# Mixed attention on one Trainium2 core: queries and keys projected once, by halves of the heads' channels, with scores as two products of 32 rows a head

**Trace summary.** One profiled execution on the slowest core, in us unless ns is written; L12 is line 12 of the kernel. 1 busy time (PEld: TensorE's weight loads), 2 busy tenths in 40 slices (PEclk: granted clock), 3 DMA queues, 4 the chain that ended last, 5 costly groups with the idle time before them and its releaser, 6 DMA issues.

```text
span 5114.0 us, 56000 instructions
## 1 busy us (share of the span) xinstructions
PE 3947.9 (77%) x19664; PEld 2230.5 (44%) x19664; DVE 2357.7 (46%) x6344; ACT 1703.0 (33%) x3857; POOL 979.2 (19%) x1385
## 2 busy tenths in 40 slices
PE   4688867788677886778866888678886788867888
PEld 2435444354443544435444354443443444434444
DVE  3463534635346443454434544346444454444543
ACT  1224412244122441224412344123441235313253
POOL 1031210311103111032110321104211041110411
PEclk8777977789778897788967889678896788967888
DMA  2101200011000210002100011000110001110011
GB/s 89 14 0 33 39 26 14 0 38 33 26 14 1 41 31 26 14 1 40 30 26 14 3 38 31 26 14 6 36 32 27 10 6 36 32 30 7 6 36 32
DMA packets 94033, 121.90 MB, mean 24 GB/s; under 512 B 22049, under 2 KB 86561, under 8 KB 92322
## 3 DMA queue, kind: packets, MB, share of 16 engines
q1 hardware_dynamic: 89890, 112.72, 10.2%
q0 software_dynamic: 3840, 5.27, 0.6%
HBM read 31.57 MB, written 2.10 MB: 7 GB/s over the span
## 4 chain that ended last, share of the span: by engine, by line
PE 49%; DVE 13%; issue 12%; SPq 8%; ACT 8%; DMA 6%; POOL 3%; POOLq 0%; DVEq 0%; ACTq 0%
SPq L363 7%; PE banks L1401 7%; PE banks L1417 3%; PE banks L1383 3%; PE banks L1445 3%; PE banks L1195 3%; PE banks L1362 2%; PE banks L1363 2%; DMA arena<-mixed_scores 2%; PE banks L1189 2%; DMA e_values<-arena 2%; DMA mixed_scores<-arena 2%; PE banks L1248 2%; PE banks L1236 1%; PE banks L1104 1%
## 5 line engine op out<-in xcount | busy, mean ns | idle before, releaser
L656 ACT ACTIVATE e_hidden<-e_hidden 128x448 f32<-128x448 f32 (+15 forms) x512 | 335.3, 656 | 743.2 <-DVE e_hidden L1008 742.5
L416 POOL TENSOR_TENSOR rstd<-var_plus_eps,constants 128x4 f32<-128x4 f32 x80 | 81.4, 1017 | 2102.0 <-DVE var_plus_eps L766 2102.0
L1008 DVE TENSOR_TENSOR e_hidden<-banks,e_hidden_table 128x448 f32<-128x448 f32 (+15 forms) x512 | 369.0, 721 | 179.1 <-PE banks L1401 177.3
L1401 PE MATMUL banks<-arena,weights_e 128*128 128x256 f32 (+7 forms) x1024 | 364.4, 484 | 57.7 <-DMA arena<-mixed_scores 56.4
L1417 PE MATMUL banks<-e_hidden,weights_e 128*64 128x32 f32 (+15 forms) x2048 | 368.7, 445 | 43.2 <-ACT e_hidden L656 41.3
L486 POOL TENSOR_TENSOR arena<-arena,weights_e 128x160 f32<-128x160 f32 (+7 forms) x256 | 199.3, 778 | 852.2 <-PE banks L1401 851.6
L1401 PE MATMUL banks<-mixed_scores,weights_e 128*128 128x128 f32 (+7 forms) x1024 | 307.0, 438 | 37.4 <-DMA mixed_scores<-arena 31.8
L1104 PE MATMUL banks<-weights_a,x_normed 128*128 128x128 f32 x256 | 78.8, 459 | 286.2 <-DVE x_normed L770 286.2
L1048 DVE TENSOR_TENSOR x<-banks,x 128x128 f32<-128x128 f32 x32 | 9.3, 292 | 595.5 <-PE banks L1452 595.5
L1219 PE MATMUL banks<-e_values,mixed_scores 128*128 128x512 bf16 (+3 forms) x512 | 159.3, 330 | 159.3 <-DMA e_values<-arena 151.7
L1401 PEld LDWEIGHTS banks<-arena,weights_e 128*128 128x128 f32 x1024 | 175.2, 195 | 233.5 <-issue 147.1
(11 more groups left out here) (280 smaller groups left out, 7912.1 us busy)
## 6 DMA issues: line engine op xcount, KB each, us to landing
mixed_scores<-w_proj_dram SPq DMA_DIRECT2D x8, 2560.0 KB, 10.3
arena<-mixed_scores SPq DMA_DIRECT2D x32, 256.0 KB
arena<-mixed_scores SPq DMA_DIRECT2D x32, 240.0 KB
arena<-mixed_scores SPq DMA_DIRECT2D x32, 224.0 KB
arena<-mixed_scores SPq DMA_DIRECT2D x32, 208.0 KB
mixed_scores<-arena SPq DMA_DIRECT2D x32, 192.0 KB
mixed_scores<-arena SPq DMA_DIRECT2D x32, 176.0 KB
mixed_scores<-arena SPq DMA_DIRECT2D x80, 64.0 KB
```

What stands on the lines that cost most here:

```text
L656: A(hid, hid, ACT.Gelu).then_inc(e_gelu, 1)
L1008: V_.tensor_tensor(e_hidden[:, n % 2, :, 0:w], PS[:, k:k + 2, 0:w], e_hidden_table[:, :, at:at + w], ALU.add).then_inc(e_hadd, 1)
L1401: ins = mm(PS[:, 2 + 2 * (n % 2) + half, 0:width(ib, g)], W["e_mix_scores"][:, P * half:P * (half + 1)], mixed(ib, g, 0, width(ib, g)), st ...
```

**Timings so far.**

| | us |
|---|---|
| median of 3 runs | 5118.08 (5112.16 to 5120.67) |
| span of the profiled execution | 5114.0 |
| TensorE products busy | 3947.9 (77%) |
| VectorE busy | 2357.7 (46%) |
| ScalarE busy | 1703.0 (33%) |
| GpSimd busy | 979.2 (19%) |
| score products (L1383), busy over all sequences | 209.0 |

**Reference program.**

```python
qkv = jnp.dot(x, w_qkv).reshape(Bx, Lx, 3, H, D)
q, k, v = ...                                   # (B, H, L, D), H = 16, D = 64
def _rotate_half(x):
    x1, x2 = jnp.split(x, 2, axis=-1)
    return jnp.concatenate([-x2, x1], axis=-1)
def _apply_rope(x, cos, sin):
    return x * cos + _rotate_half(x) * sin
q = _apply_rope(q, cos, sin)
k = _apply_rope(k, cos, sin)
scores = jnp.einsum('bhid,bhjd->bhij', q, k) * scale
kerple = -p * jnp.log1p(a * dist[None])
hdn = jax.nn.gelu(jnp.dot(concat(scores, kerple over heads), w1) + b1, approximate=False)
refined = jnp.dot(hdn, w2) + b2
weights = softmax(causal(scores + kerple + refined))
out = einsum('bhij,bhjd->bhid', weights, v) -> dot(out, w_o)
```

**Modification.** The rotated copies of the queries and keys are no longer projected. Their weights are loaded with the channels of all heads sorted by halves (first 32 channels of all 16 heads, then the last 32), so one tile of 128 partitions holds one half of four heads. A pair of products fills two banks with the two halves of the same four heads, and VectorE takes its own bank for the cosine and the other bank for the sine: 8 pairs of products serve the 16 rounds of multiplies. GpSimd subtracts for the first halves and adds for the second, and the setup turns the sign of part of the sine rows. The score of a head is now the sum of two products of 32 rows, accumulated in its bank: for each group of four heads the four first halves are issued, then the four second halves. The load of the weights is five transfers, four of which move pieces of 32 numbers.

```diff
-SETUP_KERPLE, SETUP_DVE = 19, 24
-E_PROJ = 5 * E_HEADS * E_HD
+SETUP_KERPLE, SETUP_DVE = 19, 26
+E_CHANNELS = E_HEADS * E_HD
+E_PROJ = 3 * E_CHANNELS
+FULL = 5 * E_CHANNELS
...
-                sp.dma_start(proj, w_proj[:, :]).then_inc(e_w, 16)
+                for part, at in enumerate((0, 2)):
+                    wide = w_proj[:, E_CHANNELS * at:E_CHANNELS * (at + 1)].rearrange("c (h s d) -> c h s d", h=E_HEADS, s=2)
+                    kept = proj[:, E_CHANNELS * part:E_CHANNELS * (part + 1)].rearrange("c (s h d) -> c s h d", s=2, h=E_HEADS)
+                    for half in range(2):
+                        sp.dma_start(kept[:, half], wide[:, :, half]).then_inc(e_w, 16)
+                sp.dma_start(proj[:, 2 * E_CHANNELS:3 * E_CHANNELS], w_proj[:, 4 * E_CHANNELS:5 * E_CHANNELS]).then_inc(e_w, 16)
...
                     for n in range(16):
                         pool.wait_ge(e_rope, n + 1)
-                        dst = QT if n % 2 == 0 else KT
-                        pair = tmp[:, 2 * (n % 2):2 * (n % 2) + 2, :]
-                        nc.gpsimd.tensor_tensor(dst[:, n // 2, :], pair[:, 0, :], pair[:, 1, :], ALU.add).then_inc(e_add, 1)
+                        p, half = n // 2, n % 2
+                        dst = (QT, KT)[p % 2][:, 2 * (p // 2) + half, :]
+                        pair = tmp[:, 2 * half:2 * half + 2, :]
+                        nc.gpsimd.tensor_tensor(dst, pair[:, 0, :], pair[:, 1, :],
+                                                (ALU.subtract, ALU.add)[half]).then_inc(e_add, 1)
...
+            for at in (0, 64):
+                setup(V_.tensor_scalar(W["e_sin"][at:at + 32, :], W["e_sin"][at:at + 32, :], -1.0, None, ALU.mult))
...
                 for n in range(16):
-                    dve.wait_ge(e_qk, n + 1)
+                    p, half = n // 2, n % 2
+                    dve.wait_ge(e_qk, p + 1)
                     if n >= 2:
                         dve.wait_ge(e_add, n - 1)
-                    k = 2 * (n % 2)
-                    V_.tensor_tensor(tmp[:, k, :], PS[:, k, :], W["e_cos"], ALU.mult)
-                    V_.tensor_tensor(tmp[:, k + 1, :], PS[:, k + 1, :], W["e_sin"], ALU.mult).then_inc(e_rope, 1)
+                    k, own, other = 2 * half, 2 * (p % 2) + half, 2 * (p % 2) + 1 - half
+                    V_.tensor_tensor(tmp[:, k, :], PS[:, own, :], W["e_cos"], ALU.mult)
+                    V_.tensor_tensor(tmp[:, k + 1, :], PS[:, other, :], W["e_sin"], ALU.mult).then_inc(e_rope, 1)
...
-                pe.wait_ge(e_w, 16)
-                n_ch = E_HEADS * E_HD
-                for n in range(16):
-
-                    at = 2 * n_ch * (n % 2) + P * (n // 2)
-                    k = 2 * (n % 2)
-                    if n >= 2:
-                        pe.wait_ge(e_rope, n - 1)
+                pe.wait_ge(e_w, 80)
+                for p in range(8):
+                    at = E_CHANNELS * (p % 2) + P * (p // 2)
+                    k = 2 * (p % 2)
+                    if p >= 2:
+                        pe.wait_ge(e_rope, 2 * p - 2)
                     mm(PS[:, k, :], proj[:, at:at + P], XT[:, :], start=True, stop=True)
-                    mm(PS[:, k + 1, :], proj[:, at + n_ch:at + n_ch + P], XT[:, :], start=True, stop=True).then_inc(e_qk, 1)
+                    mm(PS[:, k + 1, :], proj[:, at + E_CHANNELS // 2:at + E_CHANNELS // 2 + P], XT[:, :], start=True, stop=True).then_inc(e_qk, 1)
...
                 def scores(ib):
                     w = P * (ib + 1)
-                    for h in range(E_HEADS):
-                        n = 16 * ib + h
-                        if n >= 4 and h % 2 == 0:
-                            pe.wait_ge(e_evac, n - 2)
-                        at = 64 * (h % 2)
-                        mm(PS[:, score_bank(h), 0:w], QT[at:at + 64, h // 2, P * ib:P * (ib + 1)], KT[at:at + 64, h // 2, 0:w],
-                           start=True, stop=True).then_inc(e_sc, 1)
+                    for h4 in range(0, E_HEADS, 4):
+                        for half in range(2):
+                            for h in range(h4, h4 + 4):
+                                n = 16 * ib + h
+                                if half == 0 and n >= 4:
+                                    pe.wait_ge(e_evac, n - 3)
+                                own = slice(32 * (h % 4), 32 * (h % 4) + 32)
+                                c = 2 * (h // 4) + half
+                                ins = mm(PS[:, score_bank(h), 0:w], QT[own, c, P * ib:P * (ib + 1)], KT[own, c, 0:w],
+                                         start=half == 0, stop=half == 1)
+                                if half == 1:
+                                    ins.then_inc(e_sc, 1)
```

More of the change, by code:

```diff
@@ L177, in build @@
         b_parts = t(2 * 3, T // 2).bitcast(BF16)
-        b_qs = FREG[:, :, :].rearrange("p g j -> p (g j)")[:, E_PROJ:E_PROJ + 8 * T // 2].rearrange("p (b t) -> p b t", b=8).bitcast(BF16)
+        b_qs = FREG[:, :, :].rearrange("p g j -> p (g j)")[:, FULL:FULL + 8 * T // 2].rearrange("p (b t) -> p b t", b=8).bitcast(BF16)
         b_ks_flat = V[:, :, :, :].rearrange("p t h d -> p (t h d)")
@@ L370, in sequence @@
                     sp.wait_ge(e_pv, 2 * TT)
-                    sp.wait_ge(e_w, 16)
+                    sp.wait_ge(e_w, 80)
                 else:
@@ L1367, in values @@
                         pe.wait_ge(e_vs, r - 1)
-                    mm(PS[:, 4 + r % 2, :], tok(XT, r // 2), proj[:, 4 * n_ch + 512 * (r % 2):4 * n_ch + 512 * (r % 2 + 1)],
+                    mm(PS[:, 4 + r % 2, :], tok(XT, r // 2), proj[:, 2 * E_CHANNELS + 512 * (r % 2):2 * E_CHANNELS + 512 * (r % 2 + 1)],
                        start=True, stop=True).then_inc(e_vp, 1)
```

**Effect.** The kernel now needs 1.4% more time.

The changed kernel takes 5193.3 us (median of 4 runs, 5189.7 to 5194.9) against 5119.4 us of the kernel before (median of 4 runs, 5112.2 to 5124.5), a ratio of 1.0143 (95% interval 1.0129 to 1.0158): 74 us slower. The profiled execution spans 5193.1 us against 5114.0 us.

The account below looks back on a forecast made before the run. The prediction took TensorE to bound the projections before, VectorE and GpSimd after, and ScalarE's evictions to set the scores. 5118 - 43 (projections) + 76 (scores) = 5151 us, 5148 with some overlap; range 5105 to 5190.

Parts of the forecast that it names:

- The term of the scores: Query-key scores: ScalarE waits for issue and a whole second product, about 1.2 us in place of 0.23; 76 us over eight sequences.
- The 3 us of overlap: Scores' added wait partly hidden by products of probabilities and values; lowers the sum from 5151 to 5148 us.
- Projections: Query and key projections: TensorE's products halve, VectorE and GpSimd bind a round at 1.37 us, not 1.71; 43 us saved.
- The order of issue: Scores: a group's fourth head's first half waits for the previous group's last eviction, no second half ahead; 3.7 us at 512 columns.
- Four bands at once: Scores: four bands of 32 rows expected to run together, as two 64-row halves already do, so TensorE's time stays.
- The load in pieces of 128 bytes: Weight load at the start: over 100 us before it is needed, so it should cost nothing.
- The rival of a faster time: Scores: wait in a group grows only 0.3 us as second halves stream faster; 38 against 48 us, about 5108 us; faster 0.17.

**Why the prediction had the direction and missed the size.**

**The main cause.** The kernel became 74 us slower because every head's bank now passes through two products, one after the other, before ScalarE can evict it, and ScalarE waits for the second. Over all sequences the evictions of the scores waited 174.7 us for TensorE where they had waited 49.5 us, and the score stages grew from 250.9 to 353.5 us. With the second products left out the kernel took 5114.0 us in place of 5193.3. At full clock it is the wait in series and not TensorE's amount of work: the eight products of 32 rows of a stage's first group, whose banks are free, took 2.00 us at 512 columns, the four of 64 rows had taken 1.99. At the lower level of the clock the two are not separated: at 256 columns eight products alone took 2.09 us, four evictions 1.22, and a group with its wait 2.54. With only the scores changed and the projections as before, it took 110 us more than the kernel before, with only the projections changed 19 us less.

**Which steps failed.** The prediction added up 5118 - 43 + 76 less 3 of overlap, 5148 us, 30 us more than before; the profiled executions differ by 79.1 us. The term of the scores was too small: 76 us forecast, 102.6 measured, as it took every product at full clock, and the granted clock was 0.59 and 0.54 in the scores of 128 and 256 columns. The stretch behind the first scores stood at nothing and grew by 10.6 us, and 12.8 us came elsewhere. The 3 us of overlap did not come, and the projections gave back 3.9 us more than forecast. 26.6 + 10.6 + 12.8 + 3 - 3.9 makes the missing 49.1 us.

**Projections: right in the stage.** The prediction said that halving TensorE's products leaves VectorE and GpSimd as the limit at 1.37 us a round in place of 1.71, and that 43 us come back. The trace shows 2.74 us for two rounds, and the stage fell from 261.2 to 214.3 us, by 46.9.

**Projections: wrong in what reaches the end.** With the projections alone changed the time fell by 19 us and not by 43. TensorE, now idle between its pairs of products, has a granted clock of 0.57 in the scores of 128 columns where it had 0.93, and these take 7.1 us more in all, the stretch behind them 12.1 us more. That stretch grows where the chain goes through the value products: from the last eviction of the first scores to their end it takes 54.6 us over the eight sequences where it took 43.4, and 53.2 in the changed kernel. The chain of waits of the kernel before and of the changed one, for the same twelve records:

```profile
1025.62 5.55 PE banks L1368 x12
```

```profile
1034.33 6.73 PE banks L1382 x12
```

The prediction had taken every stage at full clock. The Trainium skill ("TensorE: Matmul & The Clock Gate", Part 1, "What's actually happening") says that a clock gate gives TensorE 1.2 GHz when cold and 2.4 GHz after sustained work. The two levels are those that this trace's granted clock shows, as 0.50 and 1.00; that work alone brings the higher one it does not bear out, as the changed kernel's scores of 256 columns were at 0.50 while TensorE was busy 10.50 of 10.95 us.

**Scores: right in kind, too small.** The prediction put the second product at 1.1, 1.9, 2.8 and 3.7 us a sequence for the four widths, 76 us over all. Measured were 2.1, 3.2, 3.3 and 4.3 us, 102.6 us over all. At 512 columns in the sequences at full clock it was 13.96 - 10.12 = 3.84 us: the count of a wait for issue and a whole product, about 1.2 us, met the 1.23 us of the trace. That the whole met 3.7 us is in part luck: the wait is 1.00 us longer three times and not four, and the first group's eviction begins 0.84 us later. It held at 384 columns too (2.84 us in a sequence at 0.95), and nearly at 128 where extra products in the projections kept the clock at 0.96 (5.62 - 4.34 = 1.28 us). It failed where the clock is low: at 256 columns and 0.50 ScalarE waits 1.33 us in a group, longer than at 512 columns at full clock. Of the missing 26.6 us, 18.1 lie in the two small widths; the rest is mostly in single sequences whose later scores ran at 0.50 (384 columns, 15.11 us in place of about 12) or about 0.9 (512 columns, 15.5 and 15.7 in place of 13.96). The prediction had scaled the full-clock time by the columns. The trace of the kernel before had the warning: 0.71 on average in the scores of 256 columns, which then cost little, as ScalarE hid it.

**The low clock has two sources.** The lighter projections lower it in the first scores: with extra products that kept TensorE busy, it rose from 0.59 to 0.85, and that stage fell by 5.9 us, but later stages lost as much and the kernel stayed at 5192.2 us. The products of 32 rows lower it as well: with the old projections and the new scores it was 0.70 at 128 columns and 0.52 at 256, where it had been 0.93 and 0.71, and with the new projections and one product a head, the granted clock at 256, 384 and 512 columns was 0.72, 0.91 and 1.00 with 64 rows and 0.50, 0.59 and 0.71 with 32 rows. The two kernels differ also in a finer wait, so it isn't shown that the height alone does it. One product of 32 rows in place of 64 cost 11 to 13 us (5114.0 us, 6 below the kernel before; 5103.0 us, 19 below).

**The order of issue: a part only.** The prediction blamed that the fourth head's first product waits for the last eviction of the group before, with no second product ahead of it. With the second products issued one head behind the first ones, the stage of 512 columns fell from 115.0 to 101.2 us, but those of 128 and 256 columns rose by 11.7 us and the kernel took 5203.6 us. Whatever the order, two products in a row stand before an eviction; only at full clock did the better order hide some of it. In that order ScalarE also waited twice in a group of four (0.25 and 0.24 us at 512 columns), and evictions overlap only when they follow each other: four in a row take 2.06 us, one alone 0.60.

**Four bands at once: right.** A first group of four heads at 512 columns, eight products, takes 2.00 us, where one after the other they would take 8 x 0.86 = 6.9 us, an estimate from the 0.86 us of a product in the projections before (half of a round of 1.71). The Trainium skill gives 3.07 times for four products of 32 rows and 512 columns ("TensorE: Matmul & The Clock Gate", Part 3, "Measured speedup vs the span model"); this trace shows 6.9 / 2.00 = 3.4.

**The load in pieces of 128 bytes: right.** With whole rows loaded the kernel took 5191.6 us, the change 5193.3.

**The overlap that the prediction allowed.** It took 3 us off for work that would hide part of the wait. No stretch shows it: the profiled execution has 102.6 us more in the score stages, 46.9 less in the projections, 10.6 more in the stretch with the value products and 12.8 more elsewhere, 79.1 in all. Of the last 12.8 us no single cause was found.

**The rival of a faster time.** The prediction gave 5108 us to a wait that grows by only 0.3 us in a group, and set its 38 us against 48 us saved, where its own sum had 43. The wait grew by 1.00 us at 512 columns (0.23 to 1.23), so this did not come about.

**What to carry to other kernels.**

Splitting a contraction into accumulated halves leaves TensorE's time as it was when bands run together and banks are free (2.00 us against 1.99 here for four heads), but it puts two products in series between a free bank and a full one (ScalarE's wait in a group grew from 0.23 to 1.23 us); where an engine evicts just behind TensorE with few banks, count that latency and not the busy time. Read the granted clock of each stage that a change touches and of the stage behind it before scaling a product's time: a stage that hides 1.2 GHz today shows it once its slack is used. A gain in one stage that comes from idling TensorE is worth only what is left after the next stages have run at the lower clock: here 19 of 46.5 us.

**What the runs showed of the hardware.**

- TensorE can be busy for nearly a whole stage and still be held at 1.2 GHz: in the scores of 256 columns of the changed kernel it was busy 10.50 of 10.95 us at a granted clock of 0.50, with products of 32 rows. With products of 64 rows and the same projections it was busy 7.51 of 7.63 us at 0.71.
- Keeping TensorE busy ahead of a stage raised the clock in that stage (0.59 to 0.85) and not in the next scores, those of 256 columns (0.54 before the extra products, 0.50 with them).
- Evictions of 128x512 from PSUM overlap when they follow each other: four in a row take 2.06 us, one alone 0.60.
